# Cross-attention and top-2 experts on one core: queries, keys and values token by token, one exponential for two heads, gate scores channel by channel

## The chip, the cores and the metric

The kernel runs on one core of a Trainium2 chip. It is written engine by engine: TensorE (matrix products and transpositions into PSUM), VectorE, ScalarE, GpSimd, and SyncE, which only starts transfers. Each engine takes its instructions in the written order, and semaphores make one wait for another. The metric is the device time of one launch in microseconds; lower is better.

## The reference

All tensors are float32. The shapes: x is 4 batches x 512 tokens x 128 channels, ctx 4 x 77 x 96, two heads of 64, eight experts of 128 x 128, of which each token takes two.

```python
ln = layernorm(layernorm(x))                       # tokens, 128 channels
xn = layernorm(ctx)                                # 77 context rows, 96 channels
q  = ln @ Wq.T
k, v = concat([xn @ Wkv.T, ln @ Wlkv.T])           # 77 + 512 keys per batch
attn = softmax(rms(q) * g_q / 8 @ (rms(k) * g_k).T + mask)
x = x + (attn @ v) @ Wo.T + bo
h = layernorm(x)
gates = softmax(h @ Wg + bg); top 2 of 8
x = x + sum over the 2 of gate * (h @ W[e] + b[e])
```

## The kernel before

A batch is four tiles of 128 tokens. Its front half normalises the tokens (`stats1`, `apply1`), transposes them (`xT`) and makes q, k and v; its rear half does attention, projection and experts. The two halves of neighbouring batches are interleaved by four tables of jobs, `TENSOR`, `VECTOR`, `SCALAR` and `GPSIMD`, one per engine: a job is a kind, a part and a number, and the tables alone set the order of each engine. In `TENSOR` a job's last field names its PSUM banks, of which there are eight; a job waits until the last user of its bank is done. The front runs in parts `FRONT` (batch 0 in two halves), the rear in parts `REAR` (batch 3 in two halves).

- `q_` (L994) and `v_` (L1012) give rows of tokens; `k_` (L1003) gives rows of channels. The squares of k go to TensorE, which sums them per head (`ssk_`, L1022); GpSimd takes the inverse root (`rk_`), and this scale enters at the exponential, one per head (`exp_`, L588). q is scaled by its own root (`rq_`, L395, then `qn_`) and transposed (`qT_`).
- Each score block (`score_`, L1077) has three products per head, of a rounded high part and a rest of each operand. Five blocks (four of tokens, one of context) belong to a batch. `value_` (L1098) multiplies their exponentials with v.
- The softmax sums: GpSimd adds block 0 to 1 (`e01_`) and block 2 to 3 (`e23_`), VectorE adds the two and the context block (`esum1_`, `esum2_`), and TensorE's column of ones sums over keys (`den_`, L1111), in four groups of 32 output rows. `denT_` turns the sums token by token for `x2_`.
- Gate: `gate_` (L1150) multiplies with the tokens stationary, eight columns each. The chosen weights are transposed (`gateT_`) and multiplied with the experts' biases (`bias_`, L1167), and VectorE adds the result to x2 (`x2b_`).
- Experts: `experts` gives four experts (512 columns) in three products. ScalarE scales `low` (L635), GpSimd adds these (`pair_`, L470, L471) and the result to VectorE's running sum of `high` (L923) in `res_` (L479), which is stored.

## Time and profile before

| | us |
|---|---|
| median of 3 runs | 128.02 |
| lowest, highest | 126.82, 130.88 |
| the profiled execution: span, first to last instruction | 123.7 |
| TensorE, VectorE, ScalarE, GpSimd busy in it | 106.9, 97.5, 76.6, 91.0 |

The page has no total time of the profiled execution beside its span, so the distance between the two kinds of time is known only as the median less the span, 4.3 us. Busy time of TensorE counts an instruction until its result has left the array, and neighbours overlap: a job's price is therefore read from its start to the next job's start, where nothing waits. A granted clock of 1.00 is 2.4 GHz, 0.50 is 1.2 GHz.

### The profile page before, as it was taken

To read this page: it belongs to the slowest core of one execution; us is meant where nothing else is said; L and a number is where in the kernel's file an instruction comes from. 1 tells how busy PE (TensorE), PEld (TensorE's weight loads), DVE (VectorE), ACT (ScalarE), POOL (GpSimd) and SP (SyncE) were. 2 spreads that over 40 slices of the span, in tenths; PEclk is the share of its full clock that TensorE was granted. 3 is DMA by queue.
4 is the path that set the end of the run, shared out by engine and by line. 5 is a ranking of instruction groups with operands and counts; after the bars stand their busy time and mean duration, and the time that the engine had idled before them with its cause. 6 is when DMAs were issued, how large, how long until landed. Compare 5 with 4: busy or idle time off the path is not lost. (4 is left out here: it accounts for less than half of the span.)

```text
span 123.7 us, 2493 instructions
## 1 busy us (share of the span) xinstructions
PE 106.9 (86%) x683; PEld 69.0 (56%) x683; DVE 97.5 (79%) x376; ACT 76.6 (62%) x177; POOL 91.0 (74%) x117
## 2 busy tenths in 40 slices
PE   0579969999999999999999899999999998589800
PEld 0366957565844763358535356464678885357500
DVE  0746899699598295766988999999899979599780
ACT  1444748784668781985846646797549484843730
POOL 5544699977985789974877191276979998868893
PEclk9999985999999999999999999999999999976995
DMA  4514540000000000000000000000010011101111
GB/s 122 119 22 130 168 169 0 5 0 0 0 3 0 5 0 0 0 0 5 0 5 0 0 0 5 0 0 5 0 42 3 3 42 42 38 10 42 42 42 42
DMA packets 5971, 3.44 MB, mean 28 GB/s; under 512 B 2407, under 2 KB 5575, under 8 KB 5959
## 3 DMA queue, kind: packets, MB, share of 16 engines
q1 hardware_dynamic: 5127, 2.93, 8.0%
q10 hardware_dynamic: 832, 0.36, 1.1%
q8 instruction: 6, 0.10, 0.3%
q14 instruction: 6, 0.05, 0.1%
HBM read 2.24 MB, written 1.05 MB: 27 GB/s over the span
## 5 line engine op out<-in xcount | busy, mean ns | idle before, releaser
L588 ACT ACTIVATE probs<-PS,shift,rk 128x512 f32<-128x512 f32 (+1 forms) x40 | 25.5, 691 | 9.6 <-PE PS L1077 9.3
L635 ACT ACTIVATE scaled<-PS,w 128x128 f32<-128x128 f32 x64 | 18.4, 375 | 9.7 <-PE PS L947 7.0
L1098 PE MATMUL PS<-probs,V_sb 128*64 128x512 f32 (+1 forms) x80 | 18.2, 532 | 0.0
L420 POOL TENSOR_TENSOR esum<-probs,probs 128x1024 f32<-128x1024 f32 (+1 forms) x5 | 10.7, 2147 | 7.2 <-ACT probs L588 7.2
L945 PE MATMUL PS<-WeH,l2H 128*128 128x512 f32 x32 | 14.3, 446 | 0.5 <-ACT scaled L635 0.5
L470 POOL TENSOR_TENSOR pair<-scaled 128x256 f32<-128x256 f32 x16 | 12.0, 751 | 2.8 <-ACT scaled L635 1.5
L946 PE MATMUL PS<-WeL,l2H 128*128 128x512 f32 x32 | 13.3, 414 | 0.0
L947 PE MATMUL PS<-WeH,l2L 128*128 128x512 f32 x32 | 13.1, 410 | 0.0
L429 POOL TENSOR_TENSOR e<-probs,probs 128x1024 f32<-128x1024 f32 (+1 forms) x5 | 9.7, 1936 | 2.6 <-ACT probs L588 2.6
L1077 PE MATMUL PS<-QH,KH 64*128 64x512 f32 (+1 forms) x40 | 9.5, 463 | 0.4 <-DVE QL L766 0.4
L719 DVE TENSOR_SCALAR xh<-x_sb,mv,rstd 128x128 f32<-128x128 f32 x16 | 8.1, 566 | 2.0 <-POOL rstd L388 2.0
L923 DVE SCALAR_TENSOR_TENSOR part<-PS,w,part 128x128 f32<-128x128 f32 x32 | 8.9, 340 | 0.0
L1077 PEld LDWEIGHTS PS<-QH,KH 64*128 64x128 f32 x40 | 4.2, 198 | 8.4 <-issue 7.2
L843 DVE TENSOR_SCALAR l<-x,mv,rstd 128x128 f32<-128x128 f32 x16 | 7.8, 542 | 1.1 <-POOL rstd L448 1.1
L471 POOL TENSOR_TENSOR low<-pair 128x128 f32<-128x128 f32 x16 | 7.7, 482 | 1.3
L945 PEld LDWEIGHTS PS<-WeH,l2H 128*128 128x128 f32 x32 | 6.4, 200 | 3.2 <-issue 1.1
L479 POOL TENSOR_TENSOR x2b<-low,acc 128x128 f32<-128x128 f32 x16 | 7.3, 462 | 0.9 <-DVE acc L923 0.7
L591 ACT ACTIVATE probs<-PS,cbias,crk 77x512 f32<-77x512 f32 (+1 forms) x10 | 6.4, 686 | 2.6 <-PE PS L1077 1.8
L1077 PE MATMUL PS<-QL,KH 64*128 64x512 f32 (+1 forms) x40 | 7.9, 381 | 0.0
L457 POOL TENSOR_TENSOR l2L<-l2T,l2H 128x512 fp32r<-128x512 f32 (+1 forms) x5 | 5.3, 1059 | 3.3 <-ACT l2H L618 3.3
L1077 PE MATMUL PS<-QH,KL 64*128 64x512 f32 (+1 forms) x40 | 7.8, 375 | 0.0
L401 POOL TENSOR_TENSOR rk<-msk,half 128x8 f32<-128x8 f32 (+1 forms) x5 | 7.1, 1424 | 0.9 <-DVE msk L743 0.9
(149 smaller groups left out, 271.3 us busy)
## 6 DMA issues: line engine op xcount, KB each, us to landing
out_dram<-x2b SPq DMA_DIRECT2D x7, 128.0 KB, 1.7
x_sb<-in_x_dram SPq DMA_DIRECT2D x3, 256.0 KB, 3.4
We_sb<-in_L_ffn_W_dram SPq DMA_DIRECT2D x1, 512.0 KB, 5.2
x_sb<-in_x_dram SPq DMA_DIRECT2D x2, 128.0 KB, 2.4
bias_raw<-in_L_ffn_b_dram SPq DMA_DIRECT2D x12, 4.0 KB
Wlkv_sb<-in_L_xattn_Wlkv_dram ACTq DMA_DIRECT2D x1, 128.0 KB, 2.8
out_dram<-x2b SPq DMA_DIRECT2D x2, 64.0 KB, 1.6
ctx_sb<-in_ctx_dram SPq DMA_DIRECT2D x1, 115.5 KB
```

The source lines that it names most:

```text
L420: pool.tensor_tensor(esum[p % 2][:, :, s], probs[p % 2][0][:, :, s], probs[p % 2][1][:, :, s], ALU.add).then_inc(e01_made, 1)
L429: pool.tensor_tensor(e23[:, :, s], probs[p % 2][2][:, :, s], probs[p % 2][3][:, :, s], ALU.add).then_inc(e23_made, 1)
L470: step(pool.tensor_tensor(pair[:], scaled[m % 2][:, 0:EH // 2], scaled[m % 2][:, EH // 2:EH], ALU.add))
L588: act.activation(probs[p % 2][n][:, h, s], ps[:, s], ACT.Exp, bias=shift[:, 0:1], scale=rk[:, b, n, h:h + 1]).then_inc(probs_made, 1)
L635: last = act.activation(scaled[m % 2][:, e], ps[:, e], ACT.Copy, scale=w[:, m, e:e + 1])
L719: last = dve.tensor_scalar(xh[:, b % 2, t], x_sb[:, b, t], mv1[:, b, t, 0:1], rstd1[:, b, t:t + 1], ALU.subtract, ALU.mult)
L923: last = dve.scalar_tensor_tensor(dst, bank("high", p, 2 * n + k)[:, e * C:(e + 1) * C], w[:, m, EH + e:EH + e + 1], src, ALU.mult, ALU.add)
L945: pe.matmul(dst, lH, rH, start=True, stop=False)
L946: pe.matmul(dst, lH, rL, start=False, stop=False)
L947: return pe.matmul(dst, lL, rH, start=False, stop=True)
L1077: last = pe.matmul(bank("score", p, n, h)[0:P if n < T else M, 0:(e - a) * P], k, queries[r, b % 2, a * P:e * P], start=(step == 0), stop= ...
L1098: last = pe.matmul(bank("value", p, 0)[h * D:(h + 1) * D, s], v, pr, start=(n == 0), stop=(n == KT - 1))
```

## The change

Nearly every function and all four tables change.

- The front half runs in eight units of two tiles; batch 3's rear runs in one piece.
- `qkv_`: one product of 384 columns a tile gives q, k and v token by token. q and k are squared, summed, scaled (`sq_`, `ssq_`, `rq_`, `qkn_`) and transposed (`qkT_`) together. The context's keys go the same way. So k carries its scale already, and `exp_` is one instruction of 1024 columns over two banks, where there were two of 512.
- Sums: `JOINED` is empty, so GpSimd adds only block 0 to 1. TensorE's ones take that sum and the other three blocks, as one accumulation of 16 products instead of four.
- `gate_` keeps the gate's weights stationary and yields eight (of 32) rows per tile, from the high part and the rest; ScalarE copies it and `gateT_` turns it.
- The biases are folded in: channel 127 of the normalised token is replaced by one. Its true value is minus the sum of the others, so row 127 of the expert weights and of the gate is subtracted from the other rows on the chip (`weS_`, `wgS_`, on GpSimd), and the bias takes its place. `bias_`, `x2b_`, `w3_` and `wT_` go.
- `weH_` is on ScalarE and `weL_` on GpSimd, both were on VectorE; `l2L_` moves from GpSimd to VectorE. GpSimd's expert sums take two tiles at a time.
- SyncE starts x of batches 2 and 3 before the expert weights. These wait for `Wg_zeroed`, which GpSimd gives in its job `blanks`.

The order of instructions near the start: VectorE from the second normalisation of batch 0 on, before:

```order
L719 TENSOR_SCALAR xh<-x_sb,mv,rstd 128x128 x2
L663 SCALAR_TENSOR_TENSOR gain<-qk_cols 128x1
L726 TENSOR_REDUCE ssq<-qsq 128x4
L782 TENSOR_SCALAR cxh<-ctx_sb,cmv,crstd 77x96 x4
L752 TENSOR_TENSOR KL<-PS,KH 128x256
```

and now (`cxh` is the normalised context):

```order
L699 TENSOR_SCALAR xh<-x_sb,mv,rstd 128x128 x2
L660 SCALAR_TENSOR_TENSOR gain<-qk_cols 128x1
L673 CAST maskf<-mask 4x77
L687 BN_STATS stat<-x_sb 128x6 x2
L690 BN_AGGR mv<-stat 128x2 x2
L744 TENSOR_SCALAR cxh<-ctx_sb,cmv,crstd 77x96 x4
L687 BN_STATS stat<-x_sb 128x6 x2
```

The mask's copy, which waits for the mask's transfer, and statistics of batch 1 stand ahead of the context's normalisation. TensorE at the same place, before:

```order
L1003 MATMUL PS<-lnT,WT 128x256
L985 MATMUL PS<-ident,xh 128x128 x2
L1022 MATMUL PS<-heads,ksq 128x2 x2
L994 MATMUL PS<-WT,lnT 128x128 x2
L1003 MATMUL PS<-lnT,WT 128x256
L1038 MATMUL PS<-ident,cxh 96x77 x4
L1012 MATMUL PS<-WT,lnT 128x128 x2
```

and now:

```order
L923 MATMUL PS<-ident,xh 128x128 x2
L932 MATMUL PS<-WT,lnT 128x384 x2
L951 MATMUL PS<-ident,cxh 96x77 x4
L932 MATMUL PS<-WT,lnT 128x384 x2
L923 MATMUL PS<-ident,xh 128x128 x2
L959 MATMUL PS<-WctxT,cT 77x256 x4
```

The context's transposition (L951) now precedes the second product of q, k and v. GpSimd around the first sum of exponentials, with what each instruction waits for, before:

```order
L411 TENSOR_TENSOR crk<-cms,half 77x8 [waits cms_made]
L420 TENSOR_TENSOR esum<-probs_0,probs_1 128x1024 [waits probs_made]
L394 TENSOR_SCALAR msq<-ssq 128x8 [waits ssq_made]
L395 TENSOR_TENSOR rq<-msq,half 128x8 [waits pool_step]
L429 TENSOR_TENSOR e<-probs_2,probs_3 128x1024 [waits probs_made]
L401 TENSOR_TENSOR rk<-msk,half 128x8 [waits msk_made]
```

and now, from inside `blanks`, which follows the first sum (L422 is `weS`):

```order
L387 AFFINE_SELECT WgS<-WgS 128x6 [waits Wg_zeroed]
L389 MEMSET two 128x128
L390 MEMSET l 128x8
L397 TENSOR_SCALAR var<-mv 128x2 [waits half_made,mv1_made]
L398 TENSOR_TENSOR rstd<-var,half 128x2 [waits pool_step]
L422 TENSOR_TENSOR We_sb<-We_sb,We_last 127x1024 [waits We_in]
L397 TENSOR_SCALAR var<-mv 128x2 [waits half_made,mv1_made]
L398 TENSOR_TENSOR rstd<-var,half 128x2 [waits pool_step]
L452 TENSOR_TENSOR x_sb<-x_sb,bo_b 128x512 [waits xh_made,bo_in]
L439 TENSOR_TENSOR e_1<-probs_0,probs_1 128x1024 [waits probs_made]
L404 TENSOR_SCALAR msq<-ssq 128x8 [waits ssq_made]
```

Between the first and the second sum GpSimd now waits for the expert weights, and the roots of batch 2 (L405) stand behind.

The diff, cut:

```diff
-REAR = ((0, 0, 4), (1, 0, 4), (2, 0, 4), (3, 0, 2), (3, 2, 4))
-
+FRONT = tuple((b, a, a + 2) for b in range(4) for a in (0, 2))
+REAR = ((0, 0, 4), (1, 0, 4), (2, 0, 4), (3, 0, 4))
+JOINED = ()
...
                 sp.dma_start(ctx_cols[:, n:n + 1], column(v)).then_inc(ctx_cols_in, 16)
+            sp.dma_start(x_sb[:, 1], xv[1]).then_inc(x_in[1], 16)
...
-            sp.dma_start(x_sb[:, 1], xv[1]).then_inc(x_in[1], 16)
             sp.dma_start(mask8[:], mask).then_inc(mask_in, 16)
-            sp.dma_start(bo_b[:], row(bo).to_broadcast([P, C])).then_inc(bias_in, 16)
-            sp.dma_start(bg_b[:], row(bg).to_broadcast([P, E])).then_inc(bias_in, 16)
-            sp.dma_start(Wg_sb[:], Wg).then_inc(Wg_in, 16)
-            sp.dma_start(We_sb[:], We.rearrange("e h o -> h e o")).then_inc(We_in, 16)
-            sp.wait_ge(blk_zeroed, 1)
-            for t in range(T):
-                for k in range(3):
-                    r = k * T * E + E * t
-                    sp.dma_start(bias_raw[r:r + E, t], be).then_inc(blk_in, 16)
             for b in range(2, B):
                 sp.dma_start(x_sb[:, b], xv[b]).then_inc(x_in[b], 16)
+            sp.dma_start(bo_b[:], row(bo).to_broadcast([P, C])).then_inc(bo_in, 16)
+            sp.dma_start(Wg_sb[:], Wg[0:P - 1]).then_inc(Wg_in, 16)
+            sp.dma_start(Wg_last[:], Wg[P - 1:P].to_broadcast([P - 1, E])).then_inc(Wg_in, 16)
+            sp.wait_ge(Wg_zeroed, 2)
+            sp.dma_start(WgS[P - 1:P, 0:E], row(bg)).then_inc(bg_in, 16)
+            sp.dma_start(We_sb[0:P - 1], We[:, 0:P - 1].rearrange("e h o -> h e o")).then_inc(We_in, 16)
+            sp.dma_start(We_last[:], We[:, P - 1:P].rearrange("e h o -> h e o").to_broadcast([P - 1, E, C])).then_inc(We_in, 16)
+            sp.dma_start(We_sb[P - 1:P], be.rearrange("(a e) o -> a e o", a=1)).then_inc(We_in, 16)
 
             stores = 0
-            for p, (b, a, e) in enumerate(REAR):
-                ov = out[b].rearrange("(p t) c -> p t c", t=T)
-                for i in range(a, e, 1 if p == len(REAR) - 1 else 2):
...
+
+                pool.memset(WgS[:], 0.0).then_inc(Wg_zeroed, 1)
+                pool.wait_ge(Wg_zeroed, 1)
+                pool.affine_select(out=WgS[:, E:E + 6], in_=WgS[:, E:E + 6], compare_op=ALU.not_equal, fill=NOT_A_LOGIT,
+                                   base=1 - P, pattern=[[0, 6]], channel_multiplier=1).then_inc(Wg_zeroed, 1)
                 pool.memset(two[:], NOT_A_LOGIT)
-                pool.memset(w3[:].bitcast(F32), 0.0)
-                pool.memset(wT[:].bitcast(F32), 0.0).then_inc(pads_made, 1)
+                pool.memset(l2[:, :, :, C - 1:C], 1.0).then_inc(pads_made, 1)
 
...
+            def weS_(p, n):
+
+                pool.wait_ge(We_in, 48)
+                pool.tensor_tensor(We_sb[0:P - 1], We_sb[0:P - 1], We_last[:], ALU.subtract).then_inc(WeS_made, 1)
+
+            def weL_(p, n):
+
+                pool.wait_ge(WeH_made, 1)
+                pool.tensor_tensor(WeL[:], We_sb[:], WeH[:].bitcast(F32), ALU.subtract).then_inc(WeL_made, 1)
+
...
             def exp_(p, n):
 
-                b, a, e = REAR[p]
-                s = slice(0, (e - a) * P)
                 act.wait_ge(shift_made, 1)
+                act.wait_ge(scores_done, after("pe", "score", p, n))
+                if p >= 2:
+
+                    act.wait_ge(values_done, after("pe", "value", p - 2, n))
+                    if n < 2:
+                        act.wait_ge(e01_made, after("pool", "e01", p - 2))
+                    elif n < T and p - 2 in JOINED:
+                        act.wait_ge(e23_made, after("pool", "e23", p - 2))
+                    else:
+                        act.wait_ge(den_done, after("pe", "den", p - 2))
+                ps = both("score", p, n)
                 if n < T:
-                    act.wait_ge(rk_made, through(FRONT, b, n + 1))
+                    act.activation(probs[p % 2][n][:], ps[:], ACT.Exp, bias=shift[:, 0:1], scale=1.0).then_inc(probs_made, 1)
                 else:
-                    act.wait_ge(crk_made, 1)
                     act.wait_ge(cbias_made, 1)
-                if p >= 2 and n == 0:
-
-                    act.wait_ge(O_done, p - 1)
-                    act.wait_ge(esum_made, p - 1)
-                for h in range(H):
-                    act.wait_ge(scores_done, H * (KT * p + n) + h + 1)
-                    ps = bank("score", p, n, h)
-                    if n < T:
-                        act.activation(probs[p % 2][n][:, h, s], ps[:, s], ACT.Exp, bias=shift[:, 0:1],
-                                       scale=rk[:, b, n, h:h + 1]).then_inc(probs_made, 1)
-                    else:
-                        act.activation(probs[p % 2][n][0:M, h, s], ps[0:M, s], ACT.Exp, bias=cbias[:, b:b + 1],
-                                       scale=crk[:, b, h:h + 1]).then_inc(probs_made, 1)
+                    act.activation(probs[p % 2][n][0:M], ps[0:M], ACT.Exp, bias=cbias[:, p:p + 1],
+                                   scale=1.0).then_inc(probs_made, 1)
 
...
+            def qkn_(p, n):
+                b, a, e = FRONT[p]
+                dve.wait_ge(rqk_made, after("pool", "rq", p))
+                dve.wait_ge(v_made, after("act", "v", p))
+                if p >= 2:
+                    dve.wait_ge(qkT_done, after("pe", "qkT", p - 2))
+                dve.tensor_tensor(qkn[:, p % 2].rearrange("p t (g d) -> p t g d", d=D),
+                                  both("qkv", p, 0)[:, :, 0:2 * C].rearrange("p t (g d) -> p t g d", d=D),
+                                  rqk[:, b, a:e].unsqueeze(3).to_broadcast([P, e - a, 2 * H, D]),
+                                  ALU.mult).then_inc(qkn_made, 1)
+
...
+            def l2L_(p, n):
+                b, a, e = REAR[p]
+                dve.wait_ge(l2H_made, after("act", "l2H", p))
+                dve.tensor_tensor(l2L[:, b % 2, a * P:e * P], bank("l2T", p, 0)[:, 0:(e - a) * P],
+                                  l2H[:, b % 2, a * P:e * P].bitcast(F32), ALU.subtract).then_inc(l2L_made, 1)
+
...
+            def qkv_(p, n):
+                b, a, e = FRONT[p]
+                free("qkv", p, 0)
+                pe.wait_ge(lnT_made, after("act", "lnT", p))
                 pe.wait_ge(WT_made, 1)
                 for t in range(a, e):
-                    last = pe.matmul(bank("q", p, 0)[:, (t - a) * C:(t - a + 1) * C], lnT[:, b % 2, t * P:(t + 1) * P],
...
+                    last = pe.matmul(both("qkv", p, 0)[:, t - a, 0:3 * C], lnT[:, b % 2, t * P:(t + 1) * P], WT[:],
+                                     start=True, stop=True)
+                last.then_inc(qkv_done, 1)
+
+            def qkT_(p, n):
+                b, a, e = FRONT[p]
+                free("qkT", p, 0)
+                pe.wait_ge(qkn_made, after("dve", "qkn", p))
+                for s in range(2):
+                    for t in range(a, e):
+                        k = s * (e - a) + t - a
+                        last = pe.transpose(bank("qkT", p, 0)[:, k * P:(k + 1) * P], qkn[:, p % 2, t - a, s * C:(s + 1) * C], ident[:])
+                last.then_inc(qkT_done, 1)
 
...
             def den_(p, n):
-                b, a, e = REAR[p]
+
                 free("den", p, 0)
-                pe.wait_ge(esum_made, p + 1)
-                pe.wait_ge(consts_made, 2)
-                c = (e - a) * P // 2
-                for h in range(H):
-                    for g in range(2):
-                        r = slice((2 * h + g) * 32, (2 * h + g + 1) * 32)
-                        last = pe.matmul(bank("den", p, 0)[r, 0:c], ones[:], esum[p % 2][:, h, g * c:(g + 1) * c],
-                                         start=True, stop=True)
+                pe.wait_ge(consts_made, 1)
+                c = S // 2
+                k = p % 2
+                sources = [(e01[k], P), (e23, P), (probs[k][T], M)] if p in JOINED else \
+                    [(e01[k], P), (probs[k][2], P), (probs[k][3], P), (probs[k][T], M)]
+                pe.wait_ge(e01_made, after("pool", "e01", p))
+                if p in JOINED:
+                    pe.wait_ge(e23_made, after("pool", "e23", p))
+                pe.wait_ge(probs_made, after_all("act", "exp", [(p, i) for i in range(KT)]))
+                for i, (src, rows) in enumerate(sources):
+                    for h in range(H):
+                        for g in range(2):
+                            r = slice((2 * h + g) * 32, (2 * h + g + 1) * 32)
+                            last = pe.matmul(bank("den", p, 0)[r, 0:c], ones[0:rows], src[0:rows, h, g * c:(g + 1) * c],
+                                             start=(i == 0), stop=(i == len(sources) - 1))
                 last.then_inc(den_done, 1)
 
...
                 b, a, e = REAR[p]
                 free("gate", p, 0)
-                pe.wait_ge(l2T_made, p + 1)
-                pe.wait_ge(Wg_in, 16)
-                for t in range(a, e):
-                    last = pe.matmul(bank("gate", p, 0)[:, (t - a) * E:(t - a + 1) * E], l2T[:, b % 2, t * P:(t + 1) * P],
-                                     Wg_sb[:], start=True, stop=True)
+                pe.wait_ge(l2L_made, after("dve", "l2L", p))
+                pe.wait_ge(WgS_made, 1)
+                pe.wait_ge(Wg_zeroed, 2)
+                pe.wait_ge(bg_in, 16)
+                for i, tokens in enumerate((l2H, l2L)):
+                    for t in range(a, e):
+                        last = pe.matmul(bank("gate", p, 0)[(t - a) * GW:(t - a + 1) * GW, 0:P], WgS[:],
+                                         tokens[:, b % 2, t * P:(t + 1) * P].bitcast(F32), start=(i == 0), stop=(i == 1))
                 last.then_inc(gate_done, 1)
 
```

## Rows read from the trace of the kernel before

**Rows 1.** Busy time by stage: stage, length, engines' busy us (instructions), granted clock, DMA.

```profile
90.00:100.00 10.00, 10.00 (x50) 8.31 (x50) 9.61 (x50) 6.71 (x23) 8.73 (x17) 1.00 0.08 28
110.00:124.00 14.00, 6.92 (x23) 5.08 (x22) 9.12 (x43) 4.79 (x17) 10.30 (x20) 0.74 0.12 37
```

**Rows 2.** Timeline of TensorE, one steady stretch: start, us, engine, line, work.

```profile
44.70 1.16 PE L1012 MATMUL PS<-WT,lnT 128*128 128x128 f32 x8
...
47.54 1.08 PE L1098 MATMUL PS<-probs,V_sb 128*64 128x512 f32 x4
...
50.41 0.50 PE L1077 MATMUL PS<-QH,KH 64*128 64x512 f32 x2
...
51.31 1.08 PE L1098 MATMUL PS<-probs,V_sb 128*64 128x512 f32 x4
52.31 1.05 PE L1022 MATMUL PS<-heads,ksq 128*128 128x2 f32 x8
53.23 0.63 PE L1141 MATMUL PS<-ident,l 128*128 128x128 f32 x4
...
54.80 0.64 PE L1111 MATMUL PS<-esum,ones 128*32 128x256 f32 x8
55.37 1.06 PE L1150 MATMUL PS<-Wg_sb,l2T 128*128 128x8 f32 x8
56.28 0.41 PE L1120 MATMUL PS<-ident,den_sb 128*128 128x128 f32 x2
```

**Rows 3.** Timeline of GpSimd, its last piece.

```profile
120.71 0.86 POOL L479 TENSOR_TENSOR x2b<-low,acc 128x128 f32<-128x128 f32 x2
```

**Rows 4.** Timeline of TensorE where batch 3 runs in halves.

```profile
78.15 0.39 PE L1077 MATMUL PS<-QH,KH 64*128 64x256 f32 x2
...
78.69 0.65 PE L1098 MATMUL PS<-probs,V_sb 128*64 128x256 f32 x4
79.28 0.38 PE L1077 MATMUL PS<-QH,KH 64*128 64x256 f32 x2
```

**Rows 5.** Groups by line and shape: busy us, mean ns, idle before.

```profile
L588 ACT ACTIVATE probs<-PS,shift,rk 128x512 f32<-128x512 f32 x24 | 17.3, 776 | 7.6 <-PE PS L1077 7.5
...
L470 POOL TENSOR_TENSOR pair<-scaled 128x256 f32<-128x256 f32 x16 | 12.0, 751 | 2.8 <-ACT scaled L635 1.5 <-POOL x2b L479 1.2
...
L395 POOL TENSOR_TENSOR rq<-msq,half 128x8 f32<-128x8 f32 x3 | 5.0, 1660 | 0.2
```

**Rows 6.** Timeline of all engines at the start.

```profile
8.04 0.33 SPq L336 DMA_DIRECT2D mask<-in_mask_BxS_bk_dram  x1
...
11.62 0.68 PE L994 MATMUL PS<-WT,lnT 128*128 128x128 f32 x4
...
17.52 0.61 PE L1077 MATMUL PS<-QH,KH 64*128 64x512 f32 x2 [0.36 <-DVE QL L766]
```

**Rows 7.** DMA issues: what, KB each, median us to landing.

```profile
We_sb<-in_L_ffn_W_dram SPq DMA_DIRECT2D x1, 512.0 KB, 5.2
...
qk_cols<-in_L_xattn_qn_g_dram SPq DMA_DIRECT2D x2, 0.2 KB, 2.4
```

**Rows 8.** Timeline of VectorE, batch 2 and the experts.

```profile
73.01 0.17 DVE L854 TENSOR_TENSOR lg<-PS,bg_b 128x32 f32<-128x32 f32 x1
...
74.97 0.60 DVE L923 SCALAR_TENSOR_TENSOR part<-PS,w,x2b 128x128 f32<-128x128 f32 x2
...
77.04 0.24 DVE L815 RECIPROCAL rden<-PS 128x4 f32<-128x4 f32 x2
...
79.59 0.18 DVE L872 TENSOR_REDUCE esm<-eg 128x4 f32<-128x32 f32 x1
...
81.32 1.62 DVE L796 TENSOR_TENSOR esum<-esum,e 128x512 f32<-128x512 f32 x1
```

**Rows 9.** Timeline, VectorE and GpSimd at one moment.

```profile
23.05 3.97 DVE L719 TENSOR_SCALAR xh<-x_sb,mv,rstd 128x128 f32<-128x128 f32 x1 [1.18 <-POOL rstd L388]
...
24.58 2.35 POOL L420 TENSOR_TENSOR esum<-probs,probs 128x1024 f32<-128x1024 f32 x1
```

More of the change, by code:

```diff
@@ L106, in build, with after, after_all, units @@
     EH = E // 2
+    GW = 32
     ORDER = tensor_jobs(TENSOR)
-    def through(parts, b, tiles):
-        return sum(pb < b or (pb == b and a < tiles) for pb, a, _ in parts)
-    def tile_number(p, i):
+    JOBS = {"pe": [job[:3] for job in ORDER], "dve": jobs_of(VECTOR), "act": jobs_of(SCALAR), "pool": jobs_of(GPSIMD)}
+    nth = {}
+    for engine, jobs in JOBS.items():
+        seen = {}
+        for kind, p, n in jobs:
+            seen[kind] = seen.get(kind, 0) + 1
+            nth[engine, kind, p, n] = seen[kind]
+    def after(engine, kind, p, n=0):
+        return nth[engine, kind, p, n]
+    def after_all(engine, kind, parts):
+        return max(nth[engine, kind, p, n] for p, n in parts)
+    def units(b):
+        return [(u, 0) for u, (ub, _, _) in enumerate(FRONT) if ub == b]
+    def rears(b):
+        return [(p, 0) for p, (pb, _, _) in enumerate(REAR) if pb == b]
+    def tiles_of(b):
+        return [(p, i) for p, (pb, a, e) in enumerate(REAR) if pb == b for i in range(e - a)]
+    def tile(p, i):
         return REAR[p][0] * T + REAR[p][1] + i
+    PAIRS = [(p, i) for p, (_, a, e) in enumerate(REAR) for i in range((e - a) // 2)]
+    def turn(p, i, back=0):
+        k = PAIRS.index((p, i)) - back
+        return k % 2 if not back else PAIRS[k] if k >= 0 else None
     banks, before, held = {}, {}, {}
@@ L641, in _ @@
+            for kind, p, n in JOBS["act"]:
+                does[kind](p, n)
         @block.vector
@@ L817, in x2_ @@
+                dve.wait_ge(denT_done, after("pe", "denT", b))
+                c = T // 2
+                sums = bank("denT", b, 0)[:, 0:c * P].rearrange("p (c h g k) -> p c h g k", c=c, h=H, g=2)
+                for g in range(a // c, e // c):
+                    divided = step(dve.reciprocal(rden[:, b, g * c:(g + 1) * c], sums[:, :, :, g, 0]))
+                dve.wait_ge(proj_done, after("pe", "proj", p))
                 dve.wait_ge(dve_step, divided)
@@ new lines, in sum_ @@
+                        if e < EH - 1:
+                            summed[i] = step(last)
+                last.then_inc(acc_made, 1)
+            does = dict(consts=consts_, gain=gain_, shift=shift_, mask=mask_, cbias=cbias_, stats1=stats1_,
+                        apply1=apply1_, ssq=ssq_, qkn=qkn_, qkL=qkL_, ctx_stats=ctx_stats_, ctx_apply=ctx_apply_, ctx_ss=ctx_ss_,
+                        ckn=ckn_, ckL=ckL_, x2=x2_, stats2=stats2_, apply2=apply2_, l2L=l2L_, logits=logits_, mark=mark_,
+                        top=top_, sum=sum_)
@@ L1157, in gateT_ @@
[L1157 to L1168 removed]
+                pe.wait_ge(gs_made, after("act", "gs", p))
@@ L1178, in experts @@
-                three(bank(kind, p, n)[:], l2H[:, b % 2, c], l2L[:, b % 2, c], rH, rL).then_inc(done, 1)
-            does = dict(warm=warm_, weights=weights_, weights2=weights2_, maskT=maskT_, xT=xT_, q=q_, k=k_, v=v_, ssk=ssk_, qT=qT_,
-                        ctxT=ctxT_, ctx_k=ctx_k_, ctx_v=ctx_v_, ctx_ss=ctx_ss_, score=score_, value=value_, den=den_, denT=denT_, proj=proj_,
-                        l2T=l2T_, gate=gate_, gateT=gateT_, bias=bias_,
+                lH, lL = (tokens[:, b % 2, t * P:(t + 1) * P] for tokens in (l2H, l2L))
@@ new lines, in experts @@
+                dst = bank(kind, p, n)
+                pe.matmul(dst, lH, rH, start=True, stop=False)
+                pe.matmul(dst, lH, rL, start=False, stop=False)
+                pe.matmul(dst, lL, rH, start=False, stop=True).then_inc(done, 1)
+            does = dict(weights=weights_, weights2=weights2_, maskT=maskT_, xT=xT_, qkv=qkv_, qkT=qkT_, ctxT=ctxT_, ckv=ckv_, ckT=ckT_,
+                        score=score_, value=value_, den=den_, denT=denT_, proj=proj_, l2T=l2T_, gate=gate_, gateT=gateT_,
```

841 lines of the change are left out of this document (333 added, 508 removed).

## The prediction

> **What bounds the kernel now.** I read the busy times by stage first, then each engine's timeline in the stage, then the chain of waits at the end. From 90 to 100 us TensorE is busy all ten microseconds, VectorE 9.61 and GpSimd 8.73 [rows 1]: three engines run near full together. The steady stretch from 44.70 to 56.28 has no idle entry on TensorE; each job starts where the last lets go [rows 2]. So in the interior TensorE's work is the time, and busy shares of the others say only how near they are. In the last 14 us it is otherwise: TensorE is busy for 6.92, its granted clock averages 0.74, and VectorE has 9.12 of work [rows 1]. The span ends 3.0 us after GpSimd begins its last additions at 120.71 [rows 3]. I therefore price the change in three pieces: up to the first score, the interior on TensorE, and the close on VectorE.
>
> **Prices on TensorE, from start to start** [rows 2]. q, k and v of one batch: 44.70 to 47.54, 2.84. A score block 0.90 (50.41 to 51.31), a value block 1.00, the squares of k summed over the heads 0.92, the softmax sums 0.57 (54.80 to 55.37), the gate 0.91. Where batch 3 runs in halves, a score block takes 0.54 and a value block 0.59 [rows 4].
>
> - q, k, v together: the same columns pass through the array, so I keep 2.84 a batch. The squares' product goes (4 x 0.92 = -3.7), four more transpositions a batch come, at about 0.5 for the four, since four stood in the row at 0.63 with its overlap (+2.0).
> - The sums: one source costs 0.57 a batch now, in 8 instructions. Four sources are 32 instructions. Without overlap between sources that is 4 x 0.57 = 2.28. The halves bound it below: what is paid once is at most a third of 0.57, so 1.7. I take 1.9, since the sources follow each other without a wait. Over four batches about +5.2, between +4.4 and +6.7.
> - The gate: two chunks of 128 columns over four groups of rows are the 256 columns of one source of the sums, so 0.6 for 0.91 (-1.3). The bias product and a transposition go (-1.2).
> - Batch 3 whole: ten score halves at 0.54 become five at 0.90 (-0.9), ten value halves at 0.59 five at 1.00 (-0.9), small ones -0.4.
> - Context and smaller units, two tiles instead of four: +0.7.
>
> Sum: -3.7 + 2.0 + 5.2 - 1.3 - 1.2 - 2.2 + 0.7 = -0.5. TensorE's work hardly changes; what is gained must come from the ends.
>
> **Off the path.** One exponential of 1024 replaces two of 512 at 0.776 [rows 5]; I guess 1.2 for 1.55, on ScalarE, which waits 7.5 us for scores there, so it is worth nothing now. GpSimd loses its second sum and the rests of l2. Its expert sums for two tiles are at most three instructions of 1.50, 0.75 and 0.75 (a 256-column addition takes 0.751 [rows 5]), 24 us for eight pairs. That lies beside VectorE's close. VectorE loses the third and fourth sums, the bias additions and the weight copies, and gains doubled sums of squares and the rests of l2. All of this is hidden by TensorE in the interior.
>
> **The start.** VectorE now copies the mask before it normalises the context. The mask is issued at 8.04 [rows 6]; a small transfer landed after 2.4 [rows 7], so 10.4. Behind it are nine small instructions (eight of VectorE's take 2.07 [rows 8]), so the context is ready at 12.4, and its transposition stands before batch 0's second product, which can start at 12.8. Before, the q product of that half started at 11.62 and the first score at 17.52 [rows 6], 5.9 later. The chain is longer now: two tiles of three products are 1.4 instead of 0.7; the root of eight elements takes 1.66 [rows 5], about 0.6 more than of four; five copies and products double in width or number, some 0.35 each. That is +3.0, and the first score comes at 12.8 + 5.9 + 3.0 = 21.7. TensorE gets two units of batch 1 done meanwhile (2.84 and transpositions), so of the 4.2 us only about 1.5 are lost.
>
> **The interior**, from the first score to the transposition of batch 2's sums: 20 scores 18.0, 17 values 17.0, four units of q, k, v 5.7, three sums 5.7, 48 transpositions at 0.14 6.7, three projections (priced as a gate) 2.7, one gate 0.6, two half experts 1.4: 57.8. I add 1.5 for short waits and a stretch at half clock. It ends at 81.0.
>
> **The close.** What VectorE still has then: seven expert sums at 2.07 (74.97 to 77.04), two x2 at 2.55 (77.04 to 79.59) [rows 8], 19.6 together. Weights and statistics take 1.73 together (79.59 to 81.32), logits and marks up to 1.96 (73.01 to 74.97): for three batches, less what the change drops, 8.7. Eight normalisations at 0.26 and three rests of l2 at 0.7 (between the 0.26 of one 128-column block and 1.04 of four): 4.2. In all 32.5. TensorE has 31.2 left and with the last sum and the end 36.3, so VectorE is late by a little, and following both orders job by job I find 3.4 of waits on VectorE (for experts' products, then for batch 3's sums). With the 3.0 of the end: 81.0 + 32.5 + 3.4 + 3.0 = 119.9 against 123.7, so -3.8.
>
> That is in the span. The page gives no other time of this execution; the median of the runs is 4.3 above the span, and I keep that distance: 128.02 - 3.8 = 124.2.
>
> **VectorE and GpSimd together.** One normalisation that started at 23.05 took 3.97, where eight instructions of that size take 2.07; it ended 0.09 after GpSimd's sum, 24.58 + 2.35 [rows 9]. The Trainium skill ("SBUF — State Buffer", section "Who interferes with whom") says that the two share a pair of ports as an exclusive lock, taken by VectorE's `tensor_scalar` in its two-port mode and by instructions with two SBUF inputs, and that the second to come is blocked to the first one's end. The row agrees with it; it speaks against this change, whose pair additions in the close are twice as long.
>
> **Rivals.**
>
> - *Forecast* (0.42), 124.2: the ends give 3.8.
> - *The start costs nothing and VectorE is not late* (0.17): the mask lands with the transfers before it, and the close is TensorE's 36.3 instead of 38.9. Then 3.5 less, 120.7. For it: VectorE's stretched instructions beside the second sums go. Against: the fixed places of the mask's copy and the transposition.
> - *VectorE is blocked in the close* (0.20): in the last three batches the normalisation and the weights each may meet an addition of 1.50 or 0.75, six meetings at 0.6 on average: +3.6, 127.8, no change. For: the row above. Against: expert sums read PSUM and one operand of SBUF, and the weights' 1.73 stood beside no such stretch. By the rule alone this would be the forecast.
> - *GpSimd waits for the expert weights* (0.15), the other side. Their transfer now starts only after the first sum of exponentials and `blanks`: scores at 21.7, three exponentials, 2.35 of sum, so about 29.5. The weights and their last row are each 512 KB, one such took 5.2 [rows 7]. Both at once, they land at 36; one after the other, at 40. Then 2.35 for `weS`, and 8.4 for a root, an addition, the second sum and batch 2's roots: 47 or 51. TensorE wants batch 2's transposition at 21.7 + 25.8 = 47.5. Behind it stand batch 2's scores, so each microsecond late is one of the time. Beyond 3.8 the kernel is slower than before, beyond 6.3 by over 2%. With 6 us late and half clock behind the wait I price it at +8, 132.2.
> - *The groups of the sums don't overlap over the four sources* (0.03): then each batch pays about 5 more, 144.
> - *Several small waits* (0.03), within 2%.
>
> **Numbers.** 2% is about what a measurement of this kernel can tell from no change; it lies at 125.5 and 130.6. Faster: the second case, 0.34 of the forecast and 0.02 of the third: 0.53. Slower: 0.04 of the third, 0.13 of the fourth and the fifth: 0.20. The rest, 0.27, is within. The range 119.5 to 131.0 leaves out the lower end of the second case (0.08) and the fourth and fifth beyond 131 (0.12); the prices of the sums alone move it by 1.5.
>
> **What would show it.** Step by step: the sums' 32 instructions in 1.7 to 2.3; q, k, v of two tiles in 1.4; TensorE idle around 10.4 to 12.4 and the first score near 21.7; `weS` ending before 41 and no wait for roots on TensorE at 47; batch 2's sums transposed near 81; VectorE over 90% busy from there with its last sum near 117. It is wrong if TensorE idles for over 3 us between 25 and 80, if the first score comes before 19, or if VectorE has normalisations of over 1 us in the close beside GpSimd's additions.

## The result and the profile after

The changed kernel takes **175.09 us** (median of 4 runs, 173.43 to 176.15) against 128.06 (126.82 to 130.88) in the same session: 1.373 times the time before, 95% interval 1.357 to 1.388. Some executions of a kernel are some per cent slower than its others, and all ratios are taken from the faster ones alone, so a ratio can differ a little from that of the medians. The forecast was 124.2 with a range to 131.0. Both the sign and the range were wrong.

The profiled execution is the longest of the four, 176.15 us; its span is 174.4. The page's slices of the span, busy tenths of each engine, clock and transfers:

```profile
span 174.4 us, 2308 instructions
...
PE   0759989699700000000019999999999999399830
...
DVE  2645688930000000000093935439688899988990
ACT  2333379367500000000002657655714737338450
POOL 2626598710000000000788087910802663926584
PEclk9999999999975555555557999999999999969998
DMA  5350000000000000000000000000000010000011
GB/s 135 80 168 1 0 2 0 5 17 24 22 22 22 22 22 22 22 22 22 3 0 4 0 2 0 0 4 0 6 0 0 0 34 30 2 32 30 30 34 60
```

These slices show one hole. From the twelfth to the nineteenth slice every compute engine shows zeros, and over the same slices the transfers run at a constant 22 GB/s with under a tenth of the DMA engines busy. Before, no slice looked like it: its 512 KB of weights landed in 5.2 us [rows 7].

The costliest groups of the page (busy, mean, idle before and what ended it) name the releaser:

```profile
L699 DVE TENSOR_SCALAR xh<-x_sb,mv,rstd 128x128 f32<-128x128 f32 x16 | 9.7, 652 | 51.5 <-POOL rstd L398 51.4
L923 PE MATMUL PS<-ident,xh 128*128 128x128 f32 x16 | 4.2, 371 | 46.7 <-DVE xh L699 46.7
...
L422 POOL TENSOR_TENSOR We_sb<-We_sb,We_last 127x1024 f32<-127x1024 f32 x1 | 2.3, 2339 | 48.5 <-DMA We_sb<-in_L_ffn_b_dram 48.5
```

Read from below: GpSimd's `weS` waited 48.5 us for its data; `rstd1 6` stands behind it in GpSimd's queue, VectorE's normalisation waits for that, TensorE for the normalisation. TensorE's first work after the hole (start, duration, in brackets the idle time before it):

```profile
91.05 1.08 PE L923 MATMUL PS<-ident,xh 128*128 128x128 f32 x4 [44.12 <-DVE xh L699]
```

The DMA queue on SP (start, duration of the issue):

```profile
10.06 2.16 SPq L350 DMA_DIRECT2D Wg_last<-in_L_ffn_Wg_dram  x1
33.37 0.22 SPq L352 DMA_DIRECT2D WgS<-in_L_ffn_bg_dram  x1
33.64 0.26 SPq L353 DMA_DIRECT2D We_sb<-in_L_ffn_W_dram  x1
33.94 22.74 SPq L354 DMA_DIRECT2D We_last<-in_L_ffn_W_dram  x1
56.72 23.85 SPq L355 DMA_DIRECT2D We_sb<-in_L_ffn_b_dram  x1
```

and GpSimd around the hole:

```profile
34.70 0.71 POOL L398 TENSOR_TENSOR rstd<-var,half 128x2 f32<-128x2 f32 x1
83.90 2.34 POOL L422 TENSOR_TENSOR We_sb<-We_sb,We_last 127x1024 f32<-127x1024 f32 x1 [48.48 <-DMA We_sb<-in_L_ffn_b_dram]
86.32 0.19 POOL L397 TENSOR_SCALAR var<-mv 128x2 f32<-128x2 f32 x1
```

The wait has the second and third issue in it: each stood over 22 us in SP's queue. That is about what the transfer ahead of it takes: 508 KB at 22 GB/s are 24 us. By the stage (stage, length, busy us of PE, PEld, DVE, ACT, POOL, clock, DMA share, GB/s) the middle of the hole is empty:

```profile
50.00:80.00 30.00, 0.00 (x0) 0.00 (x0) 0.00 (x0) 0.00 (x0) 0.00 (x0) 0.50 0.07 22
```

0.07 of 16 engines is 1.1 engines. The two transfers that the change brings here read 127 rows each.

### The profile page after: what moved, and what is told of

Its sections match the earlier page's. It is cut to its first block and busy times, and to the rows that moved or that the text cites. A ratio compares the mean times of both kernels' runs of the same rounds, so it can differ in the third digit from the quotient of the medians.

```text
span 174.4 us, 2308 instructions
## 1 busy us (share of the span) xinstructions
PE 109.5 (63%) x683; PEld 60.2 (35%) x683; DVE 88.3 (51%) x334; ACT 67.7 (39%) x153; POOL 72.4 (42%) x88
## 5 line engine op out<-in xcount | busy, mean ns | idle before, releaser
L422 POOL TENSOR_TENSOR We_sb<-We_sb,We_last 127x1024 f32<-127x1024 f32 x1 | 2.3, 2339 | 48.5 <-DMA We_sb<-in_L_ffn_b_dram 48.5
L585 ACT ACTIVATE probs<-PS,shift 128x1024 f32<-128x1024 f32 x16 | 17.6, 1114 | 9.0 <-PE PS L980 5.6
L998 PE MATMUL PS<-probs,V_sb 128*64 128x512 f32 x64 | 18.2, 647 | 0.0
L932 PE MATMUL PS<-WT,lnT 128*128 128x384 f32 x32 | 14.8, 592 | 0.0
L405 POOL TENSOR_TENSOR rqk<-msq,half 128x8 f32<-128x8 f32 x8 | 13.3, 1659 | 0.7
L472 POOL TENSOR_TENSOR pair<-scaled 128x512 f32<-128x512 f32 x8 | 10.3, 1284 | 3.9 <-ACT scaled L635 3.6
L439 POOL TENSOR_TENSOR e<-probs,probs 128x1024 f32<-128x1024 f32 x4 | 9.4, 2357 | 0.0
L480 POOL TENSOR_TENSOR x<-low,acc 128x256 f32<-128x256 f32 x8 | 5.8, 731 | 6.0 <-DVE acc L870 5.7
L706 DVE TENSOR_REDUCE ssq<-qksq 128x8 f32<-128x512 f32 x8 | 5.3, 676 | 5.7 <-ACT qksq L522 5.7
L932 PEld LDWEIGHTS PS<-WT,lnT 128*128 128x128 f32 x32 | 6.6, 226 | 4.4 <-issue 2.7
L980 PE MATMUL PS<-QH,KH 64*128 64x512 f32 x32 | 7.7, 468 | 0.5 <-DVE KL L729 0.5
```

The source lines that it names most:

```text
L405: pool.tensor_tensor(rqk[:, b, a:e], msq[:, b, a:e], half[:, 0:2 * H * (e - a)].rearrange("p (t h) -> p t h", h=2 * H), ALU.pow).then_inc( ...
L439: pool.tensor_tensor(e01[p % 2][:], probs[p % 2][0][:], probs[p % 2][1][:], ALU.add).then_inc(e01_made, 1)
L472: step(pool.tensor_tensor(pair[:], s[:, :, 0:EH // 2], s[:, :, EH // 2:EH], ALU.add))
L585: act.activation(probs[p % 2][n][:], ps[:], ACT.Exp, bias=shift[:, 0:1], scale=1.0).then_inc(probs_made, 1)
L932: last = pe.matmul(both("qkv", p, 0)[:, t - a, 0:3 * C], lnT[:, b % 2, t * P:(t + 1) * P], WT[:], start=True, stop=True)
L998: last = pe.matmul(bank("value", p, 0)[h * D:(h + 1) * D, :], v, pr, start=(n == 0), stop=(n == KT - 1))
```

## The experiments

**Theory A**: the row count; a transfer of 127 rows would run on one of the 16 DMA engines. **Theory B**: what is read (a slice of 127 of 128 rows, or one row read 127 times). **Theory C**: the compute engines' use of SBUF beside the transfers slows them. The runs below were timed in other sessions than the first comparison; the kernel before took 126.17 to 126.75 us beside them.

**1. Both transfers cut into 112 and 15 rows** (e1_rows112).

```diff
-sp.dma_start(We_sb[0:P - 1], We[:, 0:P - 1]...).then_inc(We_in, 16)
-sp.dma_start(We_last[:], We[:, P - 1:P]....to_broadcast([P - 1, E, C])).then_inc(We_in, 16)
+for r0, r1 in ((0, 112), (112, 127)):
+    sp.dma_start(We_sb[r0:r1], We[:, r0:r1]...).then_inc(We_in, 16)
+for r0, r1 in ((0, 112), (112, 127)):
+    sp.dma_start(We_last[r0:r1], We[:, P - 1:P]....to_broadcast([r1 - r0, E, C])).then_inc(We_in, 16)
```

(and the two waits for `We_in` from 48 to 80).

> The changed kernel, its expert weights and the broadcast last row each loaded as rows 0 to 111 and rows 112 to 126 instead of 127 rows at once. Theory A (a transfer of 127 rows runs on one DMA engine: 1/16 = 0.06 of the 16 engines' time, and the trace's DMA share was 0.07 at 22 GB/s from about 36 to 83 us): GpSimd's idle 48.5 us ahead of the expert weights falls under 5 us, DMA share in the load is above 0.5, and the time comes to 120 to 130 us. Theory B (the transfers are slow for what they read, a slice of 127 of 128 rows of each expert and one row read 127 times): cutting them in two pieces leaves the bytes and the order alone, the wait stays above 30 us and the time above 160. Theory C (the transfers are slow because TensorE, VectorE and the others use SBUF beside them): as B, since the kernel was idle in most of the wait anyway.

Measured: 134.57 us (5 runs), ratio to before 1.070, interval 1.061 to 1.079. Two cut transfers gave back 40 of the 47 us. From 34 to 38 us, while it loads, the DMA share is 0.67, where `after` had 0.07; over the whole load, from 31.78 to 41.63, it is 0.49:

```profile
34.00:38.00 4.00, 4.00 (x26) 1.73 (x22) 0.42 (x2) 2.86 (x4) 0.00 (x0) 1.00 0.67 144
```

GpSimd still waits:

```profile
41.63 2.37 POOL L424 TENSOR_TENSOR We_sb<-We_sb,We_last 127x1024 f32<-127x1024 f32 x1 [8.07 <-DMA We_sb<-in_L_ffn_b_dram]
```

So 40 of the 48.5 us are the row count. The wait did not fall under 5 as A had it, and the time missed its bound of 130: the issue is still late (31.8 us).

**2 and 3. One cut at a time** (e2_we_only, e3_last_only). The diff is the upper or the lower half of the one above.

> Only the expert weights proper are cut (0 to 111, 112 to 126); the broadcast last row stays one transfer of 127 rows. Theory A: each of the two 127-row transfers costs about 24 us, so the wait falls from 48.5 to about 24 and the time from 175 to about 151. Theory B, in the form that the rereading of one row is the slow one: nothing changes here, 175.

> Only the broadcast last row is cut (0 to 111, 112 to 126). Theory A: about 151, as with the other one alone. Theory B (the rereading of one row is slow, however it is cut): 175; if it is slow as one piece only, 130 or less here and 175 in the run with the other cut.

Measured: 154.69 and 154.62 us (one run each). GpSimd's wait is 26.2 us in the one and 27.8 in the other. The waits of the first:

```profile
DVE xh L700 <- POOL rstd L399: 29.7, 3, 28.8
...
POOL We_sb L423 <- DMA We_sb<-in_L_ffn_b_dram: 26.2, 1, 26.2
```

Each 127-row transfer is worth 20 us, whether it reads 127 different rows or one row 127 times. Theory A had 151, and 24 for the wait, so it is 2 to 4 us short in each; theory B falls in both forms.

**4. 126 rows and one** (e7_rows126). As experiment 1 with `((0, 126), (126, 127))`.

> The changed kernel with both transfers cut as rows 0 to 125 and row 126, instead of rows 0 to 111 and 112 to 126. Theory A in the form of the Trainium skill (page DMA: Bandwidth & Descriptors): a transfer runs on the largest number of engines up to 16 that divides it, 14 for 126 rows and 1 for 127; so the pieces of 126 rows take some 16/14 of 5.2 us and the wait is 8 to 10 us, the time about 136. Rival: only multiples of 16 (or of 8) rows are spread, and 126 rows are as slow as 127: the wait stays 48 us and the time 175.

Measured: 138.0 us (one run), 2 more than expected, and GpSimd waits 1.1 us longer than with 112 and 15:

```profile
44.91 2.35 POOL L424 TENSOR_TENSOR We_sb<-We_sb,We_last 127x1024 f32<-127x1024 f32 x1 [9.12 <-DMA We_sb<-in_L_ffn_b_dram]
```

One row less makes a transfer of half a megabyte some 20 us faster. The Trainium skill's divisor rule ("DMA: Bandwidth & Descriptors", section "Why a DMA increments its semaphore by 16 and not by 1") names 127 rows as one engine. Experiments 1 to 4 agree with it: 22 GB/s for 127 rows, and no such rate for 126 and 112. How many engines 126 rows took is not in the trace.

**5. The kernel before, with its weights as 127 + 1 rows** (e5_before_127). They go out at 9.75 us there, nothing is read twice.

```diff
-sp.dma_start(We_sb[:], We...).then_inc(We_in, 16)
+for r0, r1 in ((0, 127), (127, 128)):
+    sp.dma_start(We_sb[r0:r1], We[:, r0:r1]...).then_inc(We_in, 16)
```

> The kernel before, its expert weights (128 rows, one transfer, issued at 9.7 us) loaded as rows 0 to 126 and row 127. Nothing else differs, no row is read twice. Theory A: the 127 rows take 20 to 25 us instead of 5.2 and land at 32 to 35; VectorE, which converts these weights early and in its queue ahead of the first normalisations, waits some 13 us and the time rises from 128 to about 140. Theories B and C (the count of rows doesn't matter): 5.5 us, and 128.

Measured: 147.6 us (one run). Theory A gets the transfer right and the wait wrong. SP's queue, and VectorE's wait:

```profile
9.75 25.75 SPq L341 DMA_DIRECT2D We_sb<-in_L_ffn_W_dram  x2
35.54 4.17 SPq L346 DMA_DIRECT2D bias_raw<-in_L_ffn_b_dram  x12
39.75 0.82 SPq L348 DMA_DIRECT2D x_sb<-in_x_dram  x2
```

```profile
42.22 0.87 DVE L708 BATCH_NORM_STATS2 stat<-x_sb 128x6 f32<-128x128 f32 x4 [20.42 <-DMA x_sb<-in_x_dram]
```

In the kernel before, SP's queue had come to the same input much sooner:

```profile
14.44 0.82 SPq L347 DMA_DIRECT2D x_sb<-in_x_dram  x2
```

VectorE doesn't wait for the weights (when it comes to them, at 43.85, they have landed) but for batch 2's input, whose issue stood behind them in SP's queue and came at 39.75 instead of 14.44. The kernel loses 21 us (147.6 - 126.2), not 12: the queue is blocked, not only the transfer late. Row count alone, in a kernel with none of the change, makes the loss. It isn't the cutting in two that helped in experiments 1 to 4 either, for this transfer is cut and has become slow. B and C have nothing left.

**6. The five DMAs issued early** (e6_early112). Experiment 1, and the weights' and bias' issues moved ahead of the line `sp.wait_ge(Wg_zeroed, 2)`.

> As e1_rows112 (both transfers cut into rows 0 to 111 and 112 to 126), and the five DMAs of the expert weights and their bias issued at some 12.5 us, ahead of SP's wait for GpSimd's zeroed gate weights (31.5 us there). In e1_rows112 they were issued at 31.8 to 34.4 and landed at 41.6, and GpSimd waited 8.1 us. Theory A (what is left of that wait is lateness of the issue): they land at about 22, the wait is gone, and the time falls from 134.6 by 4 to 8, to 127 to 131. Rival: the wait hides the same time in other waits behind it (normalisation after 44 us waits for something else, the order of jobs being fixed), and the time stays within 1 us of 134.6; or the transfers collide at 12 to 22 with the late inputs of batches 2 and 3 and give some back.

Measured: 130.20 us (4 runs, 127.77 to 132.38; they spread too far for a ratio). That is 4.4 less than in experiment 1 by the medians and 4.9 by the fastest runs (132.71, 127.77). The issues go out at 12.57 to 15.44, and no wait for `We_sb` is left. From the first score to the transposition of batch 2's sums it takes 60.7 us where experiment 1 takes 64.4. So what was left of the wait was lateness of the issue, behind GpSimd's `blanks`, as the prediction's case had the order, and only about half of its 8 us was on the path.

**7. The second pair of sums back on GpSimd** (e8_sums_gpsimd). Experiment 6 and

```diff
-JOINED = ()
+JOINED = (0, 1, 2, 3)
```

with `e23 b 0` behind each `e01 b 0` in GpSimd's order.

> e6_early112 with this part of the change undone: GpSimd adds the second pair of blocks of probabilities too (four more additions of 2.36 us each, 9.4 us of GpSimd), and TensorE's sums by ones take 24 instead of 32 instructions of a batch, 0.5 us less each. Theory: the addition costs more than it saves while GpSimd has the normalisations queued behind it: 0 to 5 us slower than e6_early112. Rival: TensorE is what the interior waits for (10.00 of 10 us busy in most of its windows), GpSimd is idle half the time, and the kernel gets 1 to 2 us faster.

Measured: 134.32 us, ratio to before 1.066 (1.059 to 1.073); 4.1 us slower than experiment 6 by the medians, 6.1 by the fastest runs (133.88, 127.77). TensorE's sums take 1.4 us instead of 1.9, as expected (42.74 to 44.17). But VectorE's normalisation of batch 2's second half starts 0.07 us behind GpSimd's first sum and ends with its second, and TensorE waits for it:

```profile
29.63 2.35 POOL L441 TENSOR_TENSOR e<-probs,probs 128x1024 f32<-128x1024 f32 x1
29.70 4.72 DVE L701 TENSOR_SCALAR xh<-x_sb,mv,rstd 128x128 f32<-128x128 f32 x2 [0.37 <-POOL rstd L400]
...
31.93 2.34 POOL L448 TENSOR_TENSOR e<-probs,probs 128x1024 f32<-128x1024 f32 x1
...
34.56 0.66 PE L925 MATMUL PS<-ident,xh 128*128 128x128 f32 x2 [3.91 <-DVE xh L701]
```

With one sum (experiment 6) the same normalisation takes 2.62 us and TensorE waits 1.74. So the second sum costs TensorE 2.2 us at this place, through VectorE. That a fully busy TensorE would gain from it (the rival) is refuted: giving the sums to TensorE is a part of the change that pays, in this order of jobs.

**8. The context ahead of the mask** (e9_ctx_first). Experiment 6 and

```diff
-gain 0 0   mask 0 0   stats1 3 0   ctx_apply 0 0   stats1 2 0   ...   ctx_ss 0 0
+gain 0 0   ctx_apply 0 0   stats1 3 0   stats1 2 0   ...   ctx_ss 0 0   mask 0 0
```

> e6_early112 with VectorE's order changed in the start: the context's normalisation stands directly behind the gain, the mask's copy after the first rests of the context's keys (seven jobs later). In e6_early112 VectorE waited 3.95 us for the mask (11.32), its cxh came at 12.11, TensorE stood idle 2.74 us ahead of the context's transposition and ran at half clock up to 17, and the first score came at 23.54 against 17.52 in the kernel before. Theory: that wait is on the path; TensorE has no idle over 1 us between 7.9 and 14, the first score comes at 20 to 21, and all of it shows at the end: 3 us less, 126 to 128, the kernel before being 126.2. Rival: batch 1's first tiles, which land near 10.5, or the roots on GpSimd bound the start anyway, the first score comes after 22.5 and the time changes by less than 1 us.

Measured: **125.77 us** (12 runs), ratio 0.988, interval 0.982 to 0.994: 1.2% faster than the kernel before, clear of 1 but under the 2% that the prediction takes for a difference. It is 4.4 less than experiment 6 by the medians, 4.0 by the fastest runs (123.73, 127.77), a little more than the 3 of the theory. TensorE's start there, and the first score:

```profile
10.44 0.72 PE L953 MATMUL PS<-ident,cxh 77*96 77x77 f32 x4
10.96 1.86 PE L934 MATMUL PS<-WT,lnT 128*128 128x384 f32 x4
...
12.88 1.89 PE L961 MATMUL PS<-WctxT,cT 96*77 96x256 f32 x8
14.61 1.46 PE L934 MATMUL PS<-WT,lnT 128*128 128x384 f32 x4
...
19.83 0.50 PE L982 MATMUL PS<-QH,KH 64*128 64x512 f32 x2 [0.47 <-DVE KL L731]
```

against these of `after`:

```profile
12.82 0.72 PE L951 MATMUL PS<-ident,cxh 77*96 77x77 f32 x4 [2.07 <-DVE cxh L744]
13.33 2.85 PE L932 MATMUL PS<-WT,lnT 128*128 128x384 f32 x4
...
16.41 3.20 PE L959 MATMUL PS<-WctxT,cT 96*77 96x256 f32 x8
19.44 1.46 PE L932 MATMUL PS<-WT,lnT 128*128 128x384 f32 x4
...
24.46 0.50 PE L980 MATMUL PS<-QH,KH 64*128 64x512 f32 x2 [0.48 <-DVE KL L729]
```

The wait is gone, and the products behind it are faster too: 1.86 for 2.85 and 1.89 for 3.20. The first score comes 4.6 us sooner than in `after`, of which 2.1 are the wait and 2.3 these two. (Experiment 8 also has its weights issued early. That is not what gains here: experiment 6 has it too, and its first score comes at 23.54.)

**9. Without GpSimd's wide addition** (e10_no_pair). Experiment 8 without `pair`; the result lacks half of the experts' sum.

> e9_ctx_first without GpSimd's first addition of the experts' results (eight of 128x512, 1.28 us each; the sum of half of the experts is left out of the result). Rival of the prediction that VectorE is blocked in the close by GpSimd's two-operand additions: in e6_early112 normalisations of the last batch took 3.02 us for four, where 1.03 (4 x 0.26) is usual, and the weights' product 1.34 instead of 0.18. If these blocks are on the path, the time falls by 2 to 4 us against e9_ctx_first. If the close is bounded by VectorE's own work or by TensorE (both near full), by less than 1.

Measured: 120.59 us, ratio 0.957 (0.950 to 0.964); 5.2 us less than experiment 8 by the medians, 4.0 by the fastest runs (119.75, 123.73), and in the profiled executions a span of 118.0 against 122.7. Experiment 8, VectorE:

```profile
98.27 3.02 DVE L805 TENSOR_SCALAR l<-x,mv,rstd 128x127 f32<-128x127 f32 x4
...
109.90 1.32 DVE L848 SCALAR_TENSOR_TENSOR ew<-marked,eg 128x32 f32<-128x32 f32 x1
```

and its GpSimd at the same times:

```profile
97.66 1.28 POOL L474 TENSOR_TENSOR pair<-scaled 128x512 f32<-128x512 f32 x1
99.02 0.73 POOL L475 TENSOR_TENSOR low<-pair 128x256 f32<-128x256 f32 x1
99.88 1.32 POOL L474 TENSOR_TENSOR pair<-scaled 128x512 f32<-128x512 f32 x1
...
109.89 1.29 POOL L474 TENSOR_TENSOR pair<-scaled 128x512 f32<-128x512 f32 x1
```

Without `pair` VectorE has, for the same two:

```profile
98.16 1.10 DVE L804 TENSOR_SCALAR l<-x,mv,rstd 128x127 f32<-128x127 f32 x4
...
107.94 0.19 DVE L847 SCALAR_TENSOR_TENSOR ew<-marked,eg 128x32 f32<-128x32 f32 x1
```

The instruction that starts 0.01 us behind the addition ends with it (111.22 against 111.18). VectorE's last sum ends 3.3 us sooner without `pair`, at 114.98 for 118.24; the other 1.4 of the 4.7 us of span are GpSimd's own additions after that. That VectorE was blocked, and not late for want of data, shows in its busy time from the transposition of batch 2's sums to its last sum. Its jobs are the same, yet it falls:

| VectorE in the close, us | experiment 8 | experiment 9 |
|---|---|---|
| busy | 36.7 | 32.6 |
| idle | 2.7 | 3.4 |
| from its last sum to the end | 4.5 | 3.0 |

So the block is on the path in the close. The Trainium skill's rule of the shared port pair ("SBUF — State Buffer", section "Who interferes with whom") agrees with these rows, down to the two-input product. The prediction puts the rule as blocking the second to come, yet in its [rows 9] VectorE's normalisation (23.05) started before GpSimd's sum (24.58). What had started first, by 0.07 us, was another instruction of GpSimd, and the sum followed it without a gap:

```profile
22.98 1.63 POOL L411 TENSOR_TENSOR crk<-cms,half 77x8 f32<-77x8 f32 x1
```

So VectorE can stay blocked over several instructions of GpSimd, as in experiment 7.

**10 and 11. Two other orders of the close** (e11_res_later, e12_top3_early), to beat experiment 8.

```diff
-... pair 2 0   res 2 0   pair 3 1   pair 3 0 ...            (GpSimd, the tenth)
+... pair 2 0   pair 3 1   res 2 0   pair 3 0 ...
-... logits 3 0   sum 2 1   mark 3 0   top 3 0   sum 2 0 ... (VectorE, the eleventh)
+... logits 3 0   mark 3 0   top 3 0   sum 2 1   sum 2 0 ...
-scale 2 3   scale 2 0   scale 2 1   gexp 3 0                (ScalarE, the eleventh)
+scale 2 3   gexp 3 0   scale 2 0   scale 2 1
-pair 2 1   res 2 1   pair 2 0   res 2 0                     (GpSimd, the eleventh)
+pair 2 1   pair 2 0   res 2 1   res 2 0
```

> e9_ctx_first with one pair of GpSimd's jobs in another order: the last addition of batch 2 (res 2 0) behind the expert additions pair 3 1, so that GpSimd does not wait 2.26 us at 114.25 for VectorE's sum. pair 3 1 needs ScalarE's products, which came at about 114.3, so if they and not VectorE's sum are what is late, nothing changes (within 0.5 us of e9_ctx_first). If GpSimd's queue bounds the end, 1 to 2 us less.

> e9_ctx_first with the router's last steps for batch 3 moved ahead of one expert sum: VectorE does mark 3 and top 3 before sum 2 1, ScalarE gexp 3 before scale 2 0, GpSimd pair 2 0 before res 2 1. In e9_ctx_first batch 3's weights came at 112.04, after a product that took 1.32 instead of 0.18 beside GpSimd's pair 2 0, and ScalarE waited 3.0 us for them. If that wait is on the path through ScalarE, GpSimd's last additions and the store, the time falls by 1 to 3 us against e9_ctx_first. If VectorE's queue, whose work stays the same, is the bound (its last sum ended at 118.2, the span 4.5 later), it falls by under 1 us.

Measured: 126.02 us, ratio 0.991 (0.985 to 0.996), and 126.17 us, ratio 0.997 (0.991 to 1.002). Neither gains on experiment 8, whose ratio is 0.988. In the tenth GpSimd waits for ScalarE's products instead of VectorE's sum. In the eleventh the weights come 1.6 us earlier, at 110.48 for 112.04, but the bank that `sum 2 1` frees comes later, and TensorE (2.60 us) and ScalarE wait for it:

```profile
114.31 4.28 ACT L637 ACTIVATE scaled<-PS,w 128x128 f32<-128x128 f32 x16 [3.87 <-PE PS L1085]
```

Experiment 8 stays the kernel to keep; the tenth is as fast within the noise.

## Why the prediction was wrong

The span was forecast at 119.9 and came at 174.4, 54.5 more. Its three pieces, in us, beside experiment 8:

| piece | forecast | after | experiment 8 |
|---|---|---|---|
| to the first score | 21.7 | 24.5 | 19.8 |
| to the transposition of batch 2's sums | 59.3 | 104.6 | 59.0 |
| the close | 38.9 | 45.3 | 43.8 |

**The step that failed** is in the fourth case: "The weights and their last row are each 512 KB, one such took 5.2". The row that it went by is a transfer of 128 rows. These have 127, one took about 24 us, and the next stood behind it, so that GpSimd's `weS` waited 48.5 us. The mechanism and the place were right: the late issue behind the first sum and `blanks` (33.6; the prediction had 29.5), `weS` ahead of the roots in GpSimd's queue, TensorE behind it. The size was off by nearly six times: 45.6 us (104.6 - 59.0) where I priced +8. Of these, 40.2 go with the row count (experiment 1 has 64.4 for this piece) and the rest with the late issue. The chance of 0.15 was given to a price that passed over one number of the diff, P - 1. Two places were off besides: what TensorE missed first were not batch 2's roots at 47 but batch 3's normalisation, one job behind `weS` (TensorE stood idle for 44.1 us, to 91.05); and with the landing that I had assumed (40; experiment 1 has 41.6) the case costs 4.4 us (134.6 - 130.2), about half of my 8. That experiment 1 came within 2.4 us of the 132.2 that I gave this case is therefore luck: the half that is missing is made up by the 4.9 us that the close took more than forecast.

The test that I wrote, "`weS` ending before 41", failed by 45 us (it ended at 86.2) and points at the right job. So did "TensorE idles for over 3 us between 25 and 80".

**The start** was right in its first half: the mask landed at 10.9 (10.4), the context's transposition stood at 12.82 (12.8). From there to the score I had 8.9, and it took 11.6. The difference of 2.7 is that of two products, 2.85 and 3.20 us, where the product after them took 1.46 and experiment 8 has 1.86 and 1.89. I had priced them at the speed of a busy TensorE, and they ran behind a wait of 2.07. Experiment 8 takes that wait away and gets 19.8. The granted clock reads 1.00 in both, so it does not show why they were slow. Experiment 6 hints at it. It has the same order and a wait of 2.74 at this place, and its granted clock reads 0.50 from 14 to 16 us; its two products are

```profile
13.55 2.75 PE L934 MATMUL PS<-WT,lnT 128*128 128x384 f32 x4
...
16.52 2.17 PE L961 MATMUL PS<-WctxT,cT 96*77 96x256 f32 x8
```

against 2.85 and 3.20 in `after`. So `after` probably ran at half clock there too, without a record of it; that is argued and not shown. The first product, at 7.99, took 2.77 in `after` and in experiment 8, also under a clock of 1.00.

**The interior** was right where nothing waits: 59.0 against 59.3. The sums' 32 instructions took 1.87 in experiment 8 (35.44 to 37.31), priced at 1.9; q, k and v of two tiles 1.3 to 1.5 (19.44 to 20.73 and 41.99 to 43.48 in `after`), priced at 1.4; one exponential of 1024 1.11 us, guessed at 1.2. The rival that the groups of the sums do not overlap is refuted. TensorE's balance of -0.5 fits that total; it was not measured by itself.

**The close** took 6.4 more than forecast in `after` and 4.9 in experiment 8; the 1.5 between them goes with TensorE, 34.7 busy for 33.2, at a mean granted clock of 0.94 for 0.98. The forecast left out the block of VectorE by GpSimd's additions. Of its 32.5 of work, 3.4 of waits and 3.0 of end, experiment 8 has 36.7, 2.7 and 4.5: the term of VectorE's work is 4.2 short, and the end 1.5. Experiment 9 measures the block together with the additions themselves: 4.8 of the 4.9, and its close is 39.0, the 38.9 of the forecast. That it agrees so closely is partly luck, since the forecast had those additions in its kernel and experiment 9 hasn't. The third case was therefore the true one for the close, priced at 3.6. Its argument against ("the weights' 1.73 stood beside no such stretch") was one lucky meeting: the same product took 0.18 in one batch and 1.32 in the next. The wide addition itself took 1.28, inside the bound of 1.5.

With its two transfers cut, the kernel would have been the third case and a late issue: 134.6 in experiment 1, still slower than before by 7%.

## What to carry to other kernels

Before a transfer is priced from another, compare its outer size (here the number of rows) as well as its bytes: 127 rows went at 22 GB/s, 128 rows of the same data in 5.2 us. Two such loads, each as 112 + 15 rows, were done 9.9 us after the first issue, and as 126 + 1 rows 10.9. Other counts were not tried. A diff that turns a `P` into a `P - 1` in a DMA wants its own price, and so does everything that is issued behind it on the same queue. And where a rival has the right queue and the right job, put the extreme case of its duration into the range, not the nearest row alone.
